# The remainder of a position moved to GpSimd, and inner activations of the experts turned four tiles at a time

## The chip, the cores and the metric

The kernel runs on 8 cores of one Trainium2 chip. Each core computes one element of the batch on its own; nothing is exchanged. The time is the device time of the slowest core in microseconds.

## The reference

The input `x` has shape (8, 64, 256), the context (8, 1601, 256). Three blocks follow one another, each on a layer norm of the running sum and added to it.

1. A slot attention over the context: the context is normalised and projected to keys and values; in three iterations queries come from the slots, a softmax over the slots weighs the context, and a GRU cell updates the slots.
2. A self-attention over the 64 tokens with 16 heads of 64 and a position term (CoPE):

```
G = sigmoid(sim)
P = min(reversed_cumsum(G), 63)
E = q @ pos_emb
w = P - floor(P)
sim = sim + w * E[ceil(P)] + (1 - w) * E[floor(P)]
out = softmax(sim) @ v
```

3. A feed-forward block of 8 experts, of which each token takes 2:

```
gate_up = einsum('nd,edh->enh', x, gate_up_w)        # h = 2 * 512
hidden  = silu(gate_out) * up_out
expert_out = einsum('enf,efd->end', hidden, down_w)
output = sum over the top 2 of expert_out * normalised probability
```

## The kernel before

Each engine has one program of its own, written out by hand in the order in which it is issued; semaphores tie them together. An instruction that waits holds back everything behind it on its engine. The tokens of a core are 64, so two halves of the 256 features lie on the 128 partitions (`C = 2`).

**Slot attention** (to about 67 us). It isn't touched. GpSimd squares context tiles (L375), takes powers of -1/2 for the norms (L350, L367, L390), makes a table (L382) and the low parts of weights (L357).

**Self-attention, the position ladder** (about 76 to 88 us). For the two halves g of the heads, each 128x256 elements, VectorE scans the gates into positions `pos` (L1330), rounds them (L1338, L1342) and has the whole part as an int16 shift (L1346). The table entries E are then picked without a gather: for each bit 32, 16, 8, 4, 2 of the shift, VectorE makes a mask of that bit (`set_mask`, L1322), copies the table shifted by that bit under the mask (`shift_pick`, L1386) and ScalarE moves the part of the table for the other buffer (`move`, L573). `set_even` (L1327) keeps the shift without its last bit as `even`. The remainder against it, `fr = -even - pos`, is made on VectorE by `rest` (L1351), once for each half, between the first picks (bit 32) and the mask of bit 8. Its number lies between -1 and 1, and its sign says which neighbour of the entry is to be mixed in. At the end, `drops` (L1401) takes differences of neighbouring entries, and `neighbours` (L1406, L1408) multiplies them with max(fr, 0) and min(fr, 0) into `toward`. TensorE adds entry and neighbours into the scores in PSUM by products with the identity (L895). ScalarE, between the moves of bits 32 and 16, copies the values out of PSUM (L578). Fillers on TensorE (`idle`, L637) stand in the places where it would wait; the second run of them waits for the pick of bit 4.

**Experts** (from about 99 us). The order on TensorE is: up products of experts 0, 1, 2 and the turn of expert 0; then for e from 0 to 7 the up products of e+3, the turn of e+1, the down products of e. `up` (L970) multiplies the 64 tokens with 512 columns for each half of the features, results in PSUM bank e % 3. ScalarE takes the tanh of the gate half (L614), VectorE makes twice the silu (L1461) and multiplies it with the token's share and the up half into `hid[:, e % 2]` (L1478). `turn_hidden` (L978) transposes its two tiles of 128x128 into PSUM, ScalarE copies them to `hidT[:, e % 2]` (`take_hidden`, L608), and `down` (L987) multiplies them with the down weights and adds all experts up in one PSUM tile. A product into `hid` waits until the turn of two experts earlier has read its half.

The weights of the experts are loaded by SyncE's queue well ahead of their use; the change doesn't touch any transfer. GpSimd's queue has only `ln_scale(1)` (at 69.5 us) and `ln_scale(2)` (at 97.5 us) behind the slot attention.

Of the kernel before, what the change touches and what calls it, by code (L numbers as in the profile page):

```python
# [19 lines left out]
ALU = mybir.AluOpType  # L20
# [19 lines left out]
def perceiver_program(nc, d, shapes):  # L40
# [15 lines left out]
    with ExitStack() as ctx:  # L56
# [118 lines left out]
        def over(words, dt=F32):  # L175
# [36 lines left out]
        hid = over(2 * FH).rearrange("p (k n) -> p k n", k=2)  # L212
        hidT = over(2 * C * P).rearrange("p (k c n) -> p k c n", k=2, c=C)

# [20 lines left out]
            o_full y_full x3T_done logits_full e2_in e2_out  # L235
            up_full th_done sg_done hid_done hT_full hT_done down_done y_done mask_made step""".split()
        S = {n: sem(n) for n in names}
# [10 lines left out]
         aT_done, o_full, y_full, x3T_done, logits_full, e2_in, e2_out,  # L248
         up_full, th_done, sg_done, hid_done, hT_full, hT_done, down_done, y_done, mask_made, step) = (S[n] for n in names)

# [26 lines left out]
        UP = [bank[:, k, :] for k in range(UPS)]  # L277
        HT = [bank[:, 3 + k, 0:C * P] for k in range(2)]
        OUT = bank[:, 5, 0:P]
# [52 lines left out]
        def _(pool):  # L332
# [52 lines left out]
            for s in range(ITERS):  # L385
# [12 lines left out]
                else:  # L398
# [3 lines left out]
                    for k in range((s - 1) * C, s * C):  # L402
                        low_weights(k)
            ln_scale(1)

            ln_scale(2)
# [3 lines left out]
        def _(act):  # L410
# [194 lines left out]
            act.activation(x3T, T, ACT.Copy).then_inc(x3T_done, 1)  # L605
            def take_hidden(e):
                act.wait_ge(hT_full, e + 1)
                act.activation(hidT[:, e % 2].rearrange("p c n -> p (c n)"), HT[e % 2], ACT.Copy).then_inc(hT_done, 1)  # L608

            for e in range(E):  # L610
                act.wait_ge(up_full, e + 1)
                if e > 1:
                    act.wait_ge(sg_done, e - 1)
                act.activation(th[:, e % 2], UP[e % UPS][:, 0:FH], ACT.Tanh, scale=0.5).then_inc(th_done, 1)  # L614
                if e == 0:
                    act.wait_ge(e2_in, 1)
                    act.activation(top[:, 3:4], top[:, 2:3], ACT.Exp).then_inc(e2_out, 1)
                if e > 1:
                    take_hidden(e - 2)
            take_hidden(E - 2)  # L620
            take_hidden(E - 1)


        @block.tensor
        def _(pe):
# [348 lines left out]

            def turn_hidden(e):
                pe.wait_ge(hid_done, e + 1)
                for j in range(C):
                    last = pe.transpose(HT[e % 2][:, j * P:(j + 1) * P], hid[:, e % 2, j * P:(j + 1) * P], ident)  # L978
                last.then_inc(hT_full, 1)

            def down(e):

                pe.wait_ge(hT_done, e + 1)
                for f in range(F // P):
                    h, j = divmod(f, C)
                    for c in range(C):
                        last = pe.matmul(OUT[c * N:(c + 1) * N], hidT[:, e % 2, j, h * N:(h + 1) * N], dn_of(e)[:, f, c],  # L987
                                         start=(e == 0 and f == 0), stop=(e == E - 1 and f == F // P - 1))
                last.then_inc(down_done, 1)
# [11 lines left out]
            for e in range(E):  # L1001
                if e + UPS < E:
                    up(e + UPS)
                if e + 1 < E:
                    turn_hidden(e + 1)
                down(e)


        @block.vector
        def _(dve):  # L1010
# [336 lines left out]

            def rest(g):

                dve.wait_ge(mask_made, 3)  # L1350
                return dve.scalar_tensor_tensor(fr[:, hv[g]], even[:, hv[g], 0:N], -1.0, pos[:, hv[g]], ALU.mult,  # L1351
                                                ALU.subtract)

            dve.wait_ge(tables_made, 5)
# [33 lines left out]
            for g in range(2):  # L1388
                shift_pick(0, g)
            half(0, rest)  # L1390
            half(1, rest)
            for i in range(1, len(BITS)):
# [6 lines left out]
            def drops(g):  # L1399
                dve.wait_ge(picked, end + g + 1)  # L1400
                return dve.tensor_tensor(drop[:, hv[g], 1:], tab[:, 0, hv[g], 0:N], tab[:, 0, hv[g], 1:], ALU.subtract)  # L1401

            def neighbours(g):

                dve.wait_ge(half_step[g], half_steps[g])
                dve.scalar_tensor_tensor(toward[:, 0, hv[g]], fr[:, hv[g]], 0.0, drop[:, hv[g], 0:N], ALU.max,  # L1406
                                         ALU.mult).then_inc(up_done, 1)
                dve.scalar_tensor_tensor(toward[:, 1, hv[g]], fr[:, hv[g]], 0.0, drop[:, hv[g], 1:], ALU.min,  # L1408
                                         ALU.mult).then_inc(down_part, 1)
# [61 lines left out]
            for e in range(E):  # L1471
                k = e % 2
                if e:
                    twice_silu(e)
                dve.wait_ge(sg_done, e + 1)
                if e > 1:
                    dve.wait_ge(hT_full, e - 1)
                dve.scalar_tensor_tensor(hid[:, k], sg[:, k], share[:, e:e + 1], UP[e % UPS][:, FH:2 * FH], ALU.mult,  # L1478
                                         ALU.mult).then_inc(hid_done, 1)
# [68 lines left out]
```

## Time and profile before

| | |
|---|---|
| median of 2 runs | 130.2 us (128.73 and 131.67) |
| profiled execution | 128.63 us |
| its span on the slowest core (core 4) | 126.8 us |
| spans of the 8 cores | 124.5 to 126.8 us |
| busy: PE | 113.4 us (89%) |
| busy: DVE | 73.9 us (58%) |
| busy: ACT | 56.0 us (44%) |
| busy: POOL | 20.7 us (16%) |
| chain of waits by engine | PE 53%, issue 25%, DVE 17%, ACT 2% |

PE is TensorE's products, PEld its weight loads, DVE is VectorE, ACT is ScalarE, POOL is GpSimd. Many of PE's busy microseconds are fillers (L637, 28.5 us), so its share doesn't tell where the time is set; the stages have to be looked at one by one. The times of rows are microseconds from the start of the span, durations in the forms "ns" are marked so. A merged row (x2, x8) covers instructions that run on from one to the next.

### The profile page before, as it was taken

What the parts mean: (1) busy time and instruction counts of PE and PEld (TensorE: products, weight loads), DVE (VectorE), ACT (ScalarE), POOL (GpSimd) and SP (SyncE); (2) the same over time, 40 slices, a digit from 0 to 9 for tenths busy, and PEclk for the clock granted to TensorE, in tenths of its full rate; (3) what the DMA queues carried; (4) which work ended last, traced back from release to release, by engine and by line L of the source; (5) the groups of instructions that cost most, each with busy time, mean ns of one, the idle gap of its engine ahead of it and who ended that gap; (6) DMA issues with size and microseconds to landing.
All of it is one profiled execution on the core that took longest, in us unless ns stands there. A gap on an engine that the chain in (4) does not pass through costs nothing.

```text
span 126.8 us, 3237 instructions; the slowest of 8 cores (124.5 to 126.8 us)
## 1 busy us (share of the span) xinstructions
PE 113.4 (89%) x1299; PEld 72.5 (57%) x1299; DVE 73.9 (58%) x256; ACT 56.0 (44%) x177; POOL 20.7 (16%) x31
## 2 busy tenths in 40 slices
PE   6999964999998889896998999949889999999992
PEld 2547844559967776496653593417374324555571
DVE  5277698684573982759556229999724583322310
ACT  4003899865353994359940225260530124222220
POOL 4023156400002109230480000000001000000000
PEclk9999997699899999999999999999999999999999
DMA  1999999899999994000003999998000000000000
GB/s 33 212 259 279 333 369 348 292 342 360 333 305 363 327 337 164 3 5 0 5 0 114 315 292 305 279 306 362 25 0 0 5 0 0 0 0 0 8 0 21
DMA packets 4927, 21.24 MB, mean 168 GB/s; under 512 B 942, under 2 KB 1457, under 8 KB 3505
## 3 DMA queue, kind: packets, MB, share of 16 engines
q1 hardware_dynamic: 4767, 20.78, 50.7%
q10 hardware_dynamic: 146, 0.26, 0.7%
q8 instruction: 10, 0.16, 0.6%
q14 instruction: 4, 0.03, 0.1%
HBM read 20.97 MB, written 0.07 MB: 166 GB/s over the span
## 4 chain that ended last, share of the span: by engine, by line
PE 53%; issue 25%; DVE 17%; ACT 2%; POOL 1%; POOLq 0%; DVEq 0%
PE bank L970 11%; PE bank L637 7%; PE bank L987 6%; PE bank L630 6%; PE bank L789 6%; PE bank L676 5%; PE bank L757 2%; PE bank L978 2%; PE bank L658 2%; DVE e L1114 2%; DVE mx L1120 2%; DVE arena L1236 1%; DVE e L1161 1%; PE bank L719 1%; PE bank L666 1%
## 5 line engine op out<-in xcount | busy, mean ns | idle before, releaser
L637 PE MATMUL bank<-idle 128*128 128x512 f16 x104 | 28.5, 411 | 3.4 <-DVE arena L1386 1.7
L637 PEld LDWEIGHTS bank<-idle 128*128 128x128 f16 x104 | 10.1, 107 | 15.6 <-issue 4.5
L472 ACT ACTIVATE e<-e,shift,rinv 128x64 f32<-128x64 f32 x31 | 13.2, 428 | 1.0 <-DVE shift L1127 1.0
L789 PE MATMUL bank<-arena,e 128*64 128x129 f32 x156 | 9.9, 279 | 2.2 <-DVE e L1161 2.2
L630 PE MATMUL bank<-q,arena 128*128 128x64 f16 x234 | 8.8, 199 | 2.7 <-DVE arena L1236 2.6
L789 PEld LDWEIGHTS bank<-arena,e 128*64 128x64 f32 x156 | 8.6, 137 | 3.3 <-DVE e L1161 3.0
L357 POOL TENSOR_TENSOR aqk<-aqk 128x1024 f16<-128x1024 f32 x4 | 8.4, 2130 | 11.7 <-ACT aqk L464 5.9
L630 PEld LDWEIGHTS bank<-q,arena 128*128 128x128 f16 x234 | 8.0, 102 | 3.5 <-DVE arena L1236 3.1
L614 ACT ACTIVATE arena<-bank 128x256 f32<-128x256 f32 x8 | 3.1, 384 | 15.4 <-PE bank L970 15.4
L1461 DVE SCALAR_TENSOR_TENSOR arena<-arena,bank 128x256 f32<-128x256 f32 x8 | 3.4, 420 | 10.7 <-ACT arena L614 10.7
L350 POOL TENSOR_TENSOR ln_r<-ln_var,minus_half 128x1 f32<-128x1 f32 x3 | 1.7, 554 | 35.2 <-DVE ln_var L1029 35.2
L970 PE MATMUL bank<-gu_early,arena 128*64 128x512 f32 x32 | 7.3, 597 | 0.0
L676 PE MATMUL bank<-arena 128*128 128x512 f32 (+1 forms) x16 | 6.3, 551 | 0.0
L630 PE MATMUL bank<-h,arena 128*128 128x64 f16 x108 | 4.9, 193 | 1.2 <-DVE h L1226 0.9
L472 ACT ACTIVATION_READ_ACCUMULATOR e<-e,shift,rinv 128x1 f32 x31 | 5.8, 187 | 0.0
L630 PEld LDWEIGHTS bank<-h,arena 128*128 128x128 f16 x108 | 4.1, 98 | 2.6 <-DVE h L1226 1.9
L1114 DVE TENSOR_TENSOR e<-bank,rb 128x256 f32<-128x256 f32 (+1 forms) x7 | 3.1, 447 | 3.5 <-ACT rb L452 2.4
L1236 DVE TENSOR_TENSOR arena<-bank,arena 128x512 f16<-128x512 f32 (+1 forms) x7 | 4.4, 647 | 1.2 <-ACT arena L418 1.2
L390 POOL TENSOR_TENSOR hr<-hms,minus_half 64x1 f32<-64x1 f32 x3 | 1.6, 545 | 21.0 <-DVE hms L1091 21.0
L676 PEld LDWEIGHTS bank<-arena 128*128 128x128 f32 x16 | 3.3, 217 | 2.6 <-issue 2.5
L1161 DVE TENSOR_TENSOR e<-e,rw 128x256 f32<-128x256 f32 (+2 forms) x12 | 4.5, 375 | 0.4
L573 ACT ACTIVATE arena<-arena 128x132 f32<-128x132 f32 (+3 forms) x8 | 2.6, 370 | 4.7 <-DVE arena L1386 4.7
(201 smaller groups left out, 221.0 us busy)
## 6 DMA issues: line engine op xcount, KB each, us to landing
gu_early<-in_gu SPq DMA_DIRECT2D x4, 1024.0 KB, 22.6
aqk<-in_aqk SPq DMA_DIRECT2D x1, 2048.0 KB, 19.1
dn_early<-in_dn SPq DMA_DIRECT2D x4, 512.0 KB, 23.1
aqk<-in_gu SPq DMA_DIRECT2D x2, 1024.0 KB, 10.6
arena<-in_gu SPq DMA_DIRECT2D x2, 1024.0 KB, 13.1
arena<-in_ctx_main SPq DMA_DIRECT2D x3, 516.0 KB, 8.7
av<-in_av SPq DMA_DIRECT2D x1, 1024.0 KB, 22.0
wo<-in_wo SPq DMA_DIRECT2D x1, 1024.0 KB, 21.7
```

The lines of the kernel that those rows point to most:

```text
L357: pool.tensor_tensor(aqk16[:, w, 1, c], aqk32[:, w, c], aqk16[:, w, 0, c], ALU.subtract).then_inc(aw_lo, 1)
L472: ins = act.activation(e32[:, t], e32[:, t], ACT.Exp, scale=rinv[:, t:t + 1], bias=shift[:, t:t + 1], accum_out=sm[:, t:t + 1])
L630: ins = pe.matmul(out, stat(a, c), mov(b, c), start=(first and i == 0), stop=(last and i == len(todo) - 1))
L637: pe.matmul(bank[:, b, :], idle16[:, 0:P], idle16[:], start=True, stop=True)
L676: last = pe.matmul(out, wv[:, o, e * P:(e + 1) * P], wihT[:, o, g0:g1], start=(o == 0), stop=(o == C - 1))
L789: last = pe.matmul(U[c * N:(c + 1) * N], e32[:, t], X[:, t, c], start=(t == 0), stop=(t == MT - 1))
L970: last = pe.matmul(UP[e % UPS][h * N:(h + 1) * N], x3T[:, c * N:(c + 1) * N], gu_of(e)[:, c, h].rearrange("p g n -> p (g n)"), start=(c == 0),
L987: last = pe.matmul(OUT[c * N:(c + 1) * N], hidT[:, e % 2, j, h * N:(h + 1) * N], dn_of(e)[:, f, c], start=(e == 0 and f == 0), stop=(e == ...
L1114: dve.tensor_tensor(e32[:, t0:t1], SC[k], rb[:].unsqueeze(1).broadcast_to([P, t1 - t0, N]), ALU.mult).then_inc(sc_read, 1)
L1161: dve.tensor_tensor(e32[:, t0:t1], e32[:, t0:t1], bc(rw[:, t0:t1]), ALU.mult).then_inc(a_done, 1)
L1236: dve.tensor_tensor(XT16[:, 1, :, t0 * P:t1 * P], XTP[g], XT16[:, 0, :, t0 * P:t1 * P], ALU.subtract).then_inc(XT_lo, 1)
L1461: dve.scalar_tensor_tensor(sg[:, e % 2], th[:, e % 2], 1.0, UP[e % UPS][:, 0:FH], ALU.add, ALU.mult).then_inc(sg_done, 1)
```

## The change

It has two parts.

**The remainder.** GpSimd makes it, in four instructions behind `ln_scale(1)`: it waits for `even` (`mask_made` of 3), casts each half of it from int16 into `fr` and adds `pos` to each. `rest` is gone from VectorE. The sign of `fr` is now the other one, so `drops` subtracts the other way round and `neighbours` takes min and max in each other's place; it waits for `rest_made`.

**The turns.** `turns` groups the experts as (0, 1), (2, 3), (4, 5), (6), (7). One turn of a pair transposes four tiles into one PSUM bank, and ScalarE copies all of them at once into `hidT`, which has room for four experts now and lies on the memory of `toward`. A turn of a pair waits for both of its `hid`. The order on TensorE becomes: up 0, 1, 2, turn (0, 1); up 3, down 0; up 4, down 1, turn (2, 3); up 5, down 2; up 6, down 3, turn (4, 5); up 7, down 4, turn (6); down 5, turn (7); down 6; down 7.

```diff
@@ -210,7 +210,7 @@
         th = over(2 * FH).rearrange("p (k n) -> p k n", k=2)
         sg = over(2 * FH).rearrange("p (k n) -> p k n", k=2)
         hid = over(2 * FH).rearrange("p (k n) -> p k n", k=2)
-        hidT = over(2 * C * P).rearrange("p (k c n) -> p k c n", k=2, c=C)
+        hidT = toward.rearrange("p k t n -> p (k t n)").rearrange("p (k c n) -> p k c n", k=4, c=C)
 
 
         in_x, in_wqk, in_cols, in_iw, in_wv, in_wih, in_whh = (
...
@@ -275,7 +275,9 @@
 
         UPS = 3
         UP = [bank[:, k, :] for k in range(UPS)]
-        HT = [bank[:, 3 + k, 0:C * P] for k in range(2)]
+        HT = [bank[:, 3 + k, 0:2 * C * P] for k in range(2)]
+        turns = ((0, 1), (2, 3), (4, 5), (6,), (7,))
+        turn_of = [k for k, pair in enumerate(turns) for _ in pair]
         OUT = bank[:, 5, 0:P]
 
         parts = ((0, TA // 2), (TA // 2, TA), (TA, MT))
...
@@ -402,6 +404,13 @@
                     for k in range((s - 1) * C, s * C):
                         low_weights(k)
             ln_scale(1)
+
+            pool.wait_ge(mask_made, 3)
+            for g in range(2):
+                pool.tensor_copy(fr[:, hv[g]], even[:, hv[g], 0:N]).then_inc(even_cast, 1)
+            for g in range(2):
+                pool.wait_ge(even_cast, g + 1)
+                pool.tensor_tensor(fr[:, hv[g]], pos[:, hv[g]], fr[:, hv[g]], ALU.add).then_inc(rest_made, 1)
 
             ln_scale(2)
 
...
@@ -603,9 +612,11 @@
 
             act.wait_ge(ln_turned, 3)
             act.activation(x3T, T, ACT.Copy).then_inc(x3T_done, 1)
-            def take_hidden(e):
-                act.wait_ge(hT_full, e + 1)
-                act.activation(hidT[:, e % 2].rearrange("p c n -> p (c n)"), HT[e % 2], ACT.Copy).then_inc(hT_done, 1)
+            def take_hidden(k):
+                act.wait_ge(hT_full, k + 1)
+                e0, many = turns[k][0] % 4, len(turns[k])
+                act.activation(hidT[:, e0:e0 + many].rearrange("p k c n -> p (k c n)"), HT[k % 2][:, 0:many * C * P],
+                               ACT.Copy).then_inc(hT_done, 1)
 
             for e in range(E):
                 act.wait_ge(up_full, e + 1)
...
@@ -615,10 +626,10 @@
                 if e == 0:
                     act.wait_ge(e2_in, 1)
                     act.activation(top[:, 3:4], top[:, 2:3], ACT.Exp).then_inc(e2_out, 1)
-                if e > 1:
-                    take_hidden(e - 2)
-            take_hidden(E - 2)
-            take_hidden(E - 1)
+                if e in (2, 4, 6):
+                    take_hidden(e // 2 - 1)
+            take_hidden(3)
+            take_hidden(4)
 
 
         @block.tensor
...
@@ -972,19 +983,21 @@
                                          stop=(c == C - 1))
                 last.then_inc(up_full, 1)
 
-            def turn_hidden(e):
-                pe.wait_ge(hid_done, e + 1)
-                for j in range(C):
-                    last = pe.transpose(HT[e % 2][:, j * P:(j + 1) * P], hid[:, e % 2, j * P:(j + 1) * P], ident)
+            def turn_hidden(k):
+                pe.wait_ge(hid_done, turns[k][-1] + 1)
+                for i, e in enumerate(turns[k]):
+                    for j in range(C):
+                        last = pe.transpose(HT[k % 2][:, (i * C + j) * P:(i * C + j + 1) * P],
+                                            hid[:, e % 2, j * P:(j + 1) * P], ident)
                 last.then_inc(hT_full, 1)
 
             def down(e):
 
-                pe.wait_ge(hT_done, e + 1)
+                pe.wait_ge(hT_done, turn_of[e] + 1)
                 for f in range(F // P):
                     h, j = divmod(f, C)
                     for c in range(C):
-                        last = pe.matmul(OUT[c * N:(c + 1) * N], hidT[:, e % 2, j, h * N:(h + 1) * N], dn_of(e)[:, f, c],
+                        last = pe.matmul(OUT[c * N:(c + 1) * N], hidT[:, e % 4, j, h * N:(h + 1) * N], dn_of(e)[:, f, c],
                                          start=(e == 0 and f == 0), stop=(e == E - 1 and f == F // P - 1))
                 last.then_inc(down_done, 1)
 
...
@@ -1001,9 +1014,11 @@
             for e in range(E):
                 if e + UPS < E:
                     up(e + UPS)
-                if e + 1 < E:
-                    turn_hidden(e + 1)
                 down(e)
+                if e in (1, 3):
+                    turn_hidden((e + 1) // 2)
+                elif e in (4, 5):
+                    turn_hidden(e - 1)
 
 
         @block.vector
...
@@ -1345,12 +1360,6 @@
             def shifts(g):
                 return dve.tensor_scalar(shift16[:, hv[g]], fl[:, hv[g]], -1.0, MAGIC, ALU.mult, ALU.add)
 
-            def rest(g):
-
-                dve.wait_ge(mask_made, 3)
-                return dve.scalar_tensor_tensor(fr[:, hv[g]], even[:, hv[g], 0:N], -1.0, pos[:, hv[g]], ALU.mult,
-                                                ALU.subtract)
-
             dve.wait_ge(tables_made, 5)
             dve.wait_ge(pads_made, 3)
             dve.wait_ge(gate_tanh, 1)
...
@@ -1387,8 +1396,6 @@
 
             for g in range(2):
                 shift_pick(0, g)
-            half(0, rest)
-            half(1, rest)
             for i in range(1, len(BITS)):
                 if i + 1 < len(BITS):
                     set_mask(i + 1)
...
@@ -1398,14 +1405,15 @@
 
             def drops(g):
                 dve.wait_ge(picked, end + g + 1)
-                return dve.tensor_tensor(drop[:, hv[g], 1:], tab[:, 0, hv[g], 0:N], tab[:, 0, hv[g], 1:], ALU.subtract)
+                return dve.tensor_tensor(drop[:, hv[g], 1:], tab[:, 0, hv[g], 1:], tab[:, 0, hv[g], 0:N], ALU.subtract)
 
             def neighbours(g):
 
                 dve.wait_ge(half_step[g], half_steps[g])
-                dve.scalar_tensor_tensor(toward[:, 0, hv[g]], fr[:, hv[g]], 0.0, drop[:, hv[g], 0:N], ALU.max,
+                dve.wait_ge(rest_made, g + 1)
+                dve.scalar_tensor_tensor(toward[:, 0, hv[g]], fr[:, hv[g]], 0.0, drop[:, hv[g], 0:N], ALU.min,
                                          ALU.mult).then_inc(up_done, 1)
-                dve.scalar_tensor_tensor(toward[:, 1, hv[g]], fr[:, hv[g]], 0.0, drop[:, hv[g], 1:], ALU.min,
+                dve.scalar_tensor_tensor(toward[:, 1, hv[g]], fr[:, hv[g]], 0.0, drop[:, hv[g], 1:], ALU.max,
                                          ALU.mult).then_inc(down_part, 1)
 
             def largest(g):
...
@@ -1474,7 +1482,7 @@
                     twice_silu(e)
                 dve.wait_ge(sg_done, e + 1)
                 if e > 1:
-                    dve.wait_ge(hT_full, e - 1)
+                    dve.wait_ge(hT_full, turn_of[e - 2] + 1)
                 dve.scalar_tensor_tensor(hid[:, k], sg[:, k], share[:, e:e + 1], UP[e % UPS][:, FH:2 * FH], ALU.mult,
                                          ALU.mult).then_inc(hid_done, 1)
             dve.wait_ge(down_done, E)
```

## Rows read from the trace of the kernel before

**Rows 1.** Chain of waits, experts: start us, length us, what.

```profile
106.98 0.37 PE bank L978 x2
...
107.35 1.02 PE bank L987 x16
...
108.37 1.72 PE bank L970 x8
...
110.09 0.37 PE bank L978 x2
...
122.57 1.92 PE bank L987 x32
```

**Rows 2.** Timeline, one period of the experts: start, length (us), engine, instruction.

```profile
108.09 0.25 PEld L970 LDWEIGHTS bank<-aqk,arena 128*64 128x64 f32 x4
108.20 1.89 PE L970 MATMUL bank<-aqk,arena 128*64 128x512 f32 x8
...
110.02 0.20 PEld L978 LDWEIGHTS bank<-const,arena 128*128 128x128 f32 x2 [0.81 <-issue]
110.02 0.44 PE L978 MATMUL bank<-const,arena 128*128 128x128 f32 x2
```

**Rows 3.** Timeline of the position ladder, VectorE and ScalarE.

```profile
80.96 0.29 DVE L1327 TENSOR_SCALAR arena<-arena 128x520 int16<-128x520 int16 x1
...
81.57 0.75 DVE L1351 SCALAR_TENSOR_TENSOR arena<-arena 128x256 f32<-128x256 int16 x2
...
81.94 0.57 ACT L578 ACTIVATE arena<-bank 128x512 f32<-128x512 f32 x1
...
83.06 0.64 ACT L573 ACTIVATE arena<-arena 128x196 f32<-128x196 f32 x2 [0.55 <-DVE arena L1386]
...
83.52 0.74 DVE L1386 COPY_PREDICATED arena<-arena 128x228 f32<-128x228 int16 x2
...
85.44 0.78 DVE L1386 COPY_PREDICATED arena<-arena 128x252 f32<-128x252 int16 x2 [0.21 <-ACT arena L573]
```

**Rows 4.** Timeline of TensorE, turning of the context.

```profile
13.93 1.09 PE L705 MATMUL bank<-const,arena 128*128 128x128 f32 x8
```

**Rows 5.** Timeline, first turn of the experts.

```profile
104.03 0.48 DVE L1478 SCALAR_TENSOR_TENSOR arena<-arena,bank 128x256 f32<-128x256 f32 x1
...
104.67 0.44 PE L978 MATMUL bank<-const,arena 128*128 128x128 f32 x2
```

**Rows 6.** Groups of GpSimd by line: busy us, mean ns, idle before.

```profile
L367 POOL TENSOR_TENSOR rinv<-ms_eps,minus_half 128x4 f32<-128x4 f32 x2 | 2.1, 1047 | 0.2
...
L382 POOL TENSOR_TENSOR rr<-rinv,rb 128x256 f32<-128x256 f32 x2 | 1.2, 613 | 1.6 <-ACT rb L452 1.6
...
L336 POOL TENSOR_SCALAR_AFFINE_SELECT const<-ones 128x128 f32<-128x128 f32 x1 | 0.3, 288 | 0.0
```

**Rows 7.** Timeline at 9 us on core 4, then L1087 on core 0.

```profile
9.24 1.23 POOL L375 TENSOR_TENSOR aqk<-arena 128x256 f32<-128x256 f32 x2 [2.04 <-DMA arena<-in_ctx_main]
...
9.29 0.72 DVE L1087 TENSOR_TENSOR h<-h 128x128 f16<-128x128 f32 x1
...
9.93 0.63 DVE L1246 TENSOR_SCALAR h_ws<-h 128x128 f32<-128x128 f32 x1
...
L1087 DVE TENSOR_TENSOR h<-h x1: 293/293/293, 8.2 to 8.2; 128x128 f16<-128x128 f32 x1
```

**Rows 8.** Timeline of TensorE, two standstills.

```profile
20.77 1.78 PE L630 MATMUL bank<-q,arena 128*128 128x64 f16 x30 [2.05 <-DVE arena L1236]
...
84.97 1.47 PE L637 MATMUL bank<-idle 128*128 128x512 f16 x6 [1.73 <-DVE arena L1386]
```

**Rows 9.** Stretches of TensorE: busy us, granted clock, DMA share, GB/s.

```profile
16.00:18.00 2.00, 1.22 (x20) 1.00 1.10 374
...
21.00:24.00 3.00, 3.00 (x32) 0.50 0.89 300
...
84.00:90.00 6.00, 4.93 (x21) 1.00 0.72 281
```

More of the change, by code:

```diff
@@ L235, in perceiver_program @@
             o_full y_full x3T_done logits_full e2_in e2_out
-            up_full th_done sg_done hid_done hT_full hT_done down_done y_done mask_made step""".split()
+            even_cast rest_made up_full th_done sg_done hid_done hT_full hT_done down_done y_done mask_made step""".split()
         S = {n: sem(n) for n in names}
@@ L248, in perceiver_program @@
          aT_done, o_full, y_full, x3T_done, logits_full, e2_in, e2_out,
-         up_full, th_done, sg_done, hid_done, hT_full, hT_done, down_done, y_done, mask_made, step) = (S[n] for n in names)
+         even_cast, rest_made, up_full, th_done, sg_done, hid_done, hT_full, hT_done, down_done, y_done, mask_made, step) = (S[n] for n in names)
         heads_done = [sem(f"heads_done{g}") for g in range(2)]
```

## The prediction

> **What bounds the kernel now.** I read the chain of waits first, from its end. From 104.7 us on it never leaves TensorE: for every expert it shows a turn of 0.37 us, the down products in 1.02 us and the up products in 1.72 us, and the period from one turn to the next is 110.09 - 106.98 = 3.11 us [rows 1]. So the stage of the experts pays for every nanosecond of TensorE and for nothing else. The timeline of one period shows where TensorE loses time: the up products follow the down products with their weights loaded ahead (load at 108.09, product at 108.20), but at the turn (110.02) the load and the product start together, nothing loaded ahead [rows 2].
>
> Then I read the self-attention on VectorE. From the even part at 80.96 to the last conditional copies at 85.44 it works almost without a gap: masks, copies (L1386), and in between the two remainders (L1351), 0.75 us the pair; the only idle piece is 0.21 us ahead of the last copies [rows 3]. The shift table on ScalarE follows each copy. What comes behind (products into the scores, maximum, exponentials) waits for the end of this ladder, so a shift of the ladder moves the end of the kernel one for one.
>
> **The turns.** Eight turns of two transposes become three of four and two of two. What a turn costs beside the products: the chain gives the up products 1.72 us an expert. Two experts' down products in a row, 32 records, are 1.92 us [rows 1]; the last record's own latency is in it (a record is 0.27 us, the spacing a fifth of that), so about 0.86 us each. 3.11 - 1.72 - 0.86 = 0.53 us for a turn of two. Two transposes more: two take 0.44 us here [rows 2] and eight take 1.09 in the turning of the context [rows 4], so (1.09 - 0.44) / 3 = 0.22 us for two. Three turns less save 3 x (0.53 - 0.22) = 0.93 us. Bounds: with the 1.02 us that the chain gives the down products behind a turn, a turn is 0.37 us, and 3 x (0.37 - 0.22) = 0.45 us are saved; if nothing of the 0.37 us comes back elsewhere, 1.1 us. I take 0.93, as the 1.02 us holds the start behind the turn, which goes with it.
>
> The change makes a step that the trace lacks: the up products followed directly by the down products, five times. Nearest is down to up, 64-column weights on both sides, loaded ahead, so nothing; on the far side up to turn, 1.82 us from start to start [rows 2] against 1.72, so 0.1 us. I take nothing, because the weights have the same shape as in the nearer row; the upper bound is 5 x 0.1 = 0.5 us. The Trainium skill (TensorEngine Tiling (Array Packing), Key Properties) says that changing the tiling mode drains TensorE. By it up to down is free as both are in the same mode, and the rows at the turn agree.
>
> Waits that could take the place of this: the first turn now needs the inner activations of expert 1, which end at 104.03 + 0.48 = 104.51 us, and the turn starts at 104.67 [rows 5]: 0.1 us to spare after the signal, so 0 to 0.1 us. Walked through, the others have room. An expert's tanh, silu and product (0.48 us the last [rows 5], the others at most that, so some 1.4 us) follow its up products, and for expert 3 TensorE has 0.86 + 1.72 + 0.86 us of products in between, as for expert 5. Expert 4's product on VectorE waits for the second turn, but the third turn is four product blocks away. Expert 6's waits for the third, with 1.72 + 0.86 us of cover. ScalarE's copy of four turned tiles (0.57 us for 512 columns, as L578 [rows 3]) lies beside up products of 1.72 us. If that cover were gone the copy would cost 0.57 us each time. The scratch of the turned tiles lies on that of the attention, which was read last a whole projection earlier: nothing.
>
> **The remainder.** Taken off VectorE: two instructions, 0.75 us in the pair; the next mask could be issued at 81.57, where the first remainder is now. The gain is cut by ScalarE: its copy of the values holds it until 81.94 + 0.57 = 82.51 us [rows 3], so the second move of the table starts at 82.53 in place of 83.06. Without anything else the gain is 0.55 us. The signs turned in the drops and the minimum and maximum that change places cost nothing. VectorE's two new waits ahead of the neighbours replace two ahead of the old remainders; they stand behind the last copies (85.44), and GpSimd is done before 84 (below). GpSimd's queue holds nothing behind its new work but the scale of the last layer norm, for which it now waits idle.
>
> Added on GpSimd: two casts and two sums. A sum of 128x256 is 0.61 us. A cast isn't shown; a select of one input over half the columns takes 0.29 us [rows 6]. I take 0.45, between that and its double, as a fixed part needn't double; ends 0.30 and 0.61 (a cast has one input less than a sum). In sum 2.12 us, from 81.33 (the even part is ready at 81.25).
>
> They aren't free for VectorE. At 9.24 us GpSimd starts two products of 128x256 that take 1.23 us together. VectorE's subtraction of two SBUF tiles, started at 9.29, takes 0.72 us; on core 0, where the two didn't meet, it takes 0.293. The next one, a scalar operation from SBUF to SBUF at 9.93, takes 0.63 us and ends 0.09 us after GpSimd [rows 7]. So an instruction of VectorE waited for GpSimd's running one to end, then ran its last 0.16 us, while GpSimd went on to its next with hardly a delay, and the next of VectorE waited again. VectorE gets one instruction for each of GpSimd's.
>
> Put on the ladder: cast 0 ends at 81.78, and the mask that waits for it at 81.94. Cast 1 ends at 82.28, copy (1,0) 0.25 us later (over 0.16, as it has more columns than the subtraction). Sum 0, held up some 0.12 us by that copy, ends at 83.01, copy (1,1) at 83.26. Sum 1 ends at 83.74, the next mask at 83.90. Copy (2,0) then starts at 83.92 against 83.52 before [rows 3]: **0.4 us lost**, where 0.55 were to be had. Bounds: casts of 0.30 us make it 0.1 us lost, casts of 0.61 make it 0.7.
>
> What the copies do beside GpSimd no row shows, only a subtraction and a scalar operation. The Trainium skill (SBUF — State Buffer, Who interferes with whom) says that VectorE with two SBUF inputs, or in a two-port mode, and GpSimd shut each other out for a whole instruction. By that rule mask and copy both wait and the loss of 0.4 us stands; rows 7 agree for the two kinds that they hold.
>
> **The sum.** The profiled execution took 128.63 us (span 126.8). 128.63 - 0.93 + 0.4 = **128.1 us**, 0.4% less. Of the two runs shown one is at 128.73, the other at 131.67; their median 130.2 lies 1.6 above the profiled one, and I stay with the latter.
>
> **Rivals.**
> 1. The clock, which ends on the slow side. TensorE stands still ahead of the fillers at 84.97 for 1.73 us [rows 8], waiting for copy (3,0); with the ladder 0.4 later, that is 2.1. Ahead of 20.77 us it stood for 2.05 us [rows 8], and after that ran at 0.50 of the clock (1.2 GHz) from 21 to 24, while after the 1.73 us it stayed at 1.00 [rows 9]. If it falls here, half of some 3.2 us is lost on the products that the scores wait for: +1.6, 129.7 us. It decides from a standstill near 2.05 us. Against it: ahead of the 2.05 us TensorE was itself half idle (busy 1.22 of 2 us from 16 to 18 [rows 9]), while ahead of the fillers at 84.97 a longer run of fillers (22 of them, L890) keeps it busy. Chance 0.12.
> 2. Copies aren't held up, only masks: copy (2,0) starts near 83.1, 0.4 us gained; 128.63 - 0.93 - 0.4 = 127.3. Chance 0.10.
> 3. GpSimd and VectorE don't meet, or the ladder has the full gain of 0.55: 127.15. Rows 7 speak against. Chance 0.08.
> 4. The step from up to down costs its 0.1 us five times: 128.6, no change. Chance 0.07.
> 5. A cast is far dearer, as the power of 4 elements at 1.05 us shows what GpSimd can take [rows 6]: twice 0.6 more, 129.3. The balance tips from 0.72 us a cast. Chance 0.05.
>
> My own case has the remaining 0.58; its own range, from the bounds of the cast and of the turns, is 127.6 to 128.9. With the rivals the range is 126.9 to 129.8. A difference of 2% (2.6 us), about what a measurement of this kernel tells from no change, is reached by none of the sums; I leave 0.07 for faster (both gains larger than the rows bound) and 0.08 for slower (the clock rival together with dear casts gives 130.9, and comes near), 0.85 for within.
>
> **What would show it.** In the profile after: five groups of L978-like transposes, of four, four, four, two and two, and the stage from the first turn to the output 0.9 us shorter. Casts of some 0.45 and sums of 0.61 us on GpSimd from 81.3; the mask and the two copies beside them stretched from 0.29 and 0.38 to 0.4 to 0.8 us; the last copies 0.4 later. Wrong would be: copies at 0.38 us beside GpSimd, a granted clock under 1.00 between 84 and 90, TensorE waiting for VectorE's activations ahead of a turn.

## The result, and the profile after

The changed kernel takes 129.58 us (median of 38 runs), the kernel before 128.97 us (median of 37 runs, those shown above among them). The ratio is 1.005, with a 95% interval of 1.0031 to 1.0069: **slower by half a percent**, where 0.4% faster was forecast. The time lies inside the stated range, the direction is wrong. The profiled execution took 129.35 us, its span 127.2. Medians are of all executions; ratios, and medians and means of spans, leave out those in which the cores of one die ran over 1% longer at a lower clock.

The chain of waits of the changed kernel, the stage of the experts (columns as in [rows 1]):

```profile
106.08 0.58 PE bank L990 x4
106.67 1.87 PE bank L981 x8
108.54 0.87 PE bank L1000 x16
109.41 1.72 PE bank L981 x8
111.13 0.87 PE bank L1000 x16
112.00 0.59 PE bank L990 x4
...
123.01 1.92 PE bank L1000 x32
124.93 0.02 issue
124.95 0.29 DVE y_out L1489
```

L990 is the turn, L981 the up products, L1000 the down products. A turn of four tiles is 0.59 us long, one of two was 0.37 [rows 1]: the second pair costs the 0.22 us of the forecast. Down products behind up products take 0.87 us where they took 1.02 behind a turn; the up products behind a turn take 1.87 in place of 1.72, so the 0.15 us of starting behind a turn are paid once for two experts. Each pair saves 0.15 us of turns and 0.15 us of starts. From the first turn to the output's addition it is 106.01 to 124.95 us, 18.94; before it was 104.67 [rows 5] to 124.51, 19.84. The turns save 0.90 us, nearly the 0.93 that was worked out. They sit in the stage that ends last.

Now the position ladder (timeline of core 5, the slowest; start, length, engine, instruction; a row of one instruction comes from a narrower window):

```profile
80.56 0.29 DVE L1342 TENSOR_SCALAR arena<-arena 128x520 int16<-128x520 int16 x1
...
80.92 0.80 POOL L410 CAST arena<-arena 128x256 f32<-128x256 int16 x2 [11.29 <-DVE arena L1342]
...
81.16 0.30 DVE L1337 TENSOR_SCALAR arena<-arena 128x520 int16<-128x520 int16 x1
...
81.52 0.45 DVE L1395 COPY_PREDICATED arena<-arena 128x196 f32<-128x196 int16 x1
...
81.68 1.64 POOL L413 TENSOR_TENSOR arena<-arena 128x256 f32<-128x256 f32 x2
...
81.86 0.91 DVE L1395 COPY_PREDICATED arena<-arena 128x196 f32<-128x196 int16 x1
...
82.67 0.81 DVE L1337 TENSOR_SCALAR arena<-arena 128x520 int16<-128x520 int16 x1
...
83.40 0.72 DVE L1395 COPY_PREDICATED arena<-arena 128x228 f32<-128x228 int16 x2
...
84.84 2.55 PE L648 MATMUL bank<-idle 128*128 128x512 f16 x6 [2.00 <-DVE arena L1395]
...
89.83 0.42 DVE L1421 TENSOR_REDUCE arena<-bank 128x4 f32<-128x256 f32 x1 [1.75 <-PE bank L906]
```

From the even part (L1342) to copy (2,0) it is 83.40 - 80.56 = 2.84 us; before, 83.52 - 80.96 = 2.56 [rows 3]. So 0.28 us are lost, 0.4 were forecast. VectorE and GpSimd take turns as worked out: copy (1,1) starts at 81.86 behind sum 0 (81.68 to 82.51) and ends at 82.77, 0.26 us behind it; the mask starts at 82.67 and ends at 83.48, 0.15 behind the end of sum 1 (83.32).

The last two rows are what turns the gain into a loss. Six fillers (L648) take 2.55 us where they took 1.47 [rows 8], and VectorE waits 1.75 us for the products into the scores. TensorE ran at half its clock; its stretches on core 5 (busy us, granted clock, DMA share, GB/s):

```profile
84.00:86.00 2.00, 1.16 (x4) 0.77 1.03 416
86.00:88.00 2.00, 2.00 (x6) 0.50 0.84 340
88.00:90.00 2.00, 2.00 (x10) 0.88 0.05 20
```

The page shows it in slices 26 and 27 of its clock row, counted from 0 (tenths of full speed, 9 is the highest digit):

```profile
PEclk9999996798899999999999999985999999999999
```

Before, this stretch is at 1.00 on all eight cores ([rows 9] shows core 4). After, it falls to 0.50 (1.2 GHz) on six of eight; on core 2, one of the two that stay at 1.00, the first maximum comes 7.81 us behind the even part. Ahead of it TensorE stands still for 2.00 us, which were 1.73. From the even part to the first maximum it is 9.27 us on core 5 against 7.53 before: 0.28 from the ladder, 1.46 from the clock.

In sum, on a core with the fall: 128.63 + 0.28 + 1.46 - 0.90 = 129.47 us; the profiled execution has 129.35. That it fits to 0.1 us is partly luck: core 5 reaches its even part 0.40 us earlier than core 4 did before (80.56 and 80.96), and between the span of the slowest core and the device time lie 2.15 us (129.35 - 127.2) where before there were 1.83 (128.63 - 126.8). The two nearly cancel.

The same shows in all executions. The median span of the slowest core is 127.45 us against 127.1 (53 executions of the kernel before, taken beside the experiments), 0.35 longer; the other 0.27 us of the 0.6 between the medians lie outside the spans, 2.10 us against 1.83. Averaged over all eight cores the spans are 125.84 against 125.48, 0.36 us longer, where the trace gives 0.28 - 0.90 + 1.46 x 6/8 = 0.48.

### The profile page after: what moved, and what is told of

Same layout as the page of the kernel before. It is cut to its first block, busy times and chain, and to the rows that moved or that the text cites. A ratio compares the mean times of both kernels' runs of the same rounds, so it can differ in the third digit from the quotient of the medians.

```text
span 127.2 us, 3236 instructions; the slowest of 8 cores (124.2 to 127.2 us)
## 1 busy us (share of the span) xinstructions
PE 113.5 (89%) x1299; PEld 73.7 (58%) x1299; DVE 74.3 (58%) x254; ACT 55.8 (44%) x174; POOL 23.1 (18%) x35
## 4 chain that ended last, share of the span: by engine, by line
PE 55%; DVE 21%; issue 16%; ACT 3%; POOL 3%; POOLq 0%; DVEq 0%
PE bank L981 11%; PE bank L641 8%; PE bank L648 7%; PE bank L800 6%; PE bank L1000 6%; PE bank L687 5%; PE bank L768 2%; DVE e L1129 2%; DVE mx L1135 2%; PE bank L990 2%; PE bank L669 2%; DVE arena L1251 1%; DVE e L1176 1%; POOL arena L413 1%; DVE arena L1345 1%
## 5 line engine op out<-in xcount | busy, mean ns | idle before, releaser
L648 PE MATMUL bank<-idle 128*128 128x512 f16 x104 | 29.6, 423 | 3.6 <-DVE arena L1395 2.0
L648 PEld LDWEIGHTS bank<-idle 128*128 128x128 f16 x104 | 10.3, 109 | 16.4 <-issue 5.3
L981 PE MATMUL bank<-gu_early,arena 128*64 128x512 f32 x32 | 7.3, 597 | 0.0
L1000 PEld LDWEIGHTS bank<-dn_early,arena 128*64 128x64 f32 x64 | 3.8, 137 | 2.3 <-issue 2.3
```

The costliest lines, as they stand in the source:

```text
L648: pe.matmul(bank[:, b, :], idle16[:, 0:P], idle16[:], start=True, stop=True)
L981: last = pe.matmul(UP[e % UPS][h * N:(h + 1) * N], x3T[:, c * N:(c + 1) * N], gu_of(e)[:, c, h].rearrange("p g n -> p (g n)"), start=(c == 0),
L1000: last = pe.matmul(OUT[c * N:(c + 1) * N], hidT[:, e % 4, j, h * N:(h + 1) * N], dn_of(e)[:, f, c], start=(e == 0 and f == 0), stop=(e == ...
```

## The experiments

The theory: the turns save their 0.9 us, the remainder on GpSimd costs 0.28 us of ladder because the two engines shut each other out, and the standstill that it lengthens from 1.73 to 2.00 us drops TensorE's clock, 1.46 us more. The rivals: the clock fell by chance or by something else than the standstill; the turns lose their gain again; the ladder is longer for another reason than GpSimd.

**One part at a time.** First the turns alone, with `rest` back on VectorE (the drops and neighbours have their old signs again):

```diff
-            pool.wait_ge(mask_made, 3)
-            for g in range(2):
-                pool.tensor_copy(fr[:, hv[g]], even[:, hv[g], 0:N]).then_inc(even_cast, 1)
...
+            half(0, rest)
+            half(1, rest)
```

> The new turns alone, the remainder back on VectorE as before. Theory (clock): the turns save 0.9 us of TensorE and the standstill ahead of the second run of fillers stays at 1.73 us, so the clock stays at 1.00 from 84 to 90 us on all cores: 0.9 us faster than before, ratio 0.993. Rival (the turns themselves cost: their saving is lost in some wait or in the spread over the cores): ratio 1.000 or above, though the stage of the experts is 0.9 us shorter on one core.

Measured: ratio 0.9908 (0.9875 to 0.9942), 127.99 us. The standstill is 1.73 us and the clock 1.00 from 84 to 90 us on all cores. The chain of waits:

```profile
105.39 0.59 PE bank L983 x4
...
124.26 0.29 DVE y_out L1489
```

That is 18.87 us, as in the changed kernel's chain (106.08 to 124.95); in the chain of the kernel before it was 19.77 (104.74 to 124.51). The turns keep their gain; the rival falls.

Then the remainder on GpSimd alone, with turns, copies and order on TensorE as before:

```diff
-        turns = ((0, 1), (2, 3), (4, 5), (6,), (7,))
...
             for e in range(E):
                 if e + UPS < E:
                     up(e + UPS)
+                if e + 1 < E:
+                    turn_hidden(e + 1)
                 down(e)
-                if e in (1, 3):
-                    turn_hidden((e + 1) // 2)
-                elif e in (4, 5):
-                    turn_hidden(e - 1)
```

> The remainder on GpSimd alone, turns as before. Theory (clock): ladder 0.28 us longer, standstill 2.00 us, granted clock at 0.50 for some 3 us on most cores, 1.46 us lost there; the slowest of eight cores has nearly always lost it: 1.5 to 1.7 us slower than before, ratio 1.012 to 1.013. Rival (only the ladder costs, the clock was chance in that one execution): 0.3 us slower, ratio 1.002.

Measured: ratio 1.0106 (1.0064 to 1.0147), 130.11 us, so 1.1 us and not 1.5 to 1.7. The standstill is 2.00 us, and the clock falls on five of eight cores. I took the fall as paid in full by the slowest of eight. Averaged over the eight cores the spans are 126.70 us against 125.59, 1.11 longer, and 0.28 + 1.46 x 5/8 is 1.19: with three cores free of the fall, part of it shows. In the profiled execution the slowest, core 2 with 128.8 us, has the fall; cores 5 and 6, which haven't, have 127.2 and 127.5.

**The standstill by itself.** Only the number of fillers changes; no instruction waits for them.

```diff
-            idle(3, 22)
+            idle(3, 20)
```

> The kernel before with 20 instead of 22 fillers behind the values: the standstill grows from 1.73 to 2.15 us, nothing else changes, no instruction waits for these fillers. Theory (clock): the clock falls to 0.50 around 85 us on at least six of eight cores and the products into the scores end 1.5 us later: ratio 1.010 to 1.012. Rival (the standstill is harmless): ratio 1.000.

Measured: ratio 1.0140 (1.0118 to 1.0162), 130.64 us, a little above the expected 1.012, which the interval holds. This is the kernel before in all its work, with two instructions less. On core 4, whose even part is at 79.86 us:

```profile
88.84 0.42 DVE L1413 TENSOR_REDUCE arena<-bank 128x4 f32<-128x256 f32 x1 [1.75 <-PE bank L895]
```

8.98 us from the even part to the maximum against 7.53: the clock costs 1.45 us with neither GpSimd's work nor the new turns there. The standstill is 2.15 to 2.17 us, and the clock falls on all eight cores. Core 0's stretches:

```profile
82.00:84.00 2.00, 2.00 (x9) 0.71 0.68 244
84.00:86.00 2.00, 2.00 (x6) 0.50 0.03 10
```

In the changed kernel the same edit the other way:

```diff
-            idle(3, 22)
+            idle(3, 24)
```

> The changed kernel with 24 instead of 22 fillers behind the values (0.43 us more of them), so the standstill is 1.57 instead of 2.00 us and nothing else moves. Theory (clock): the clock stays at 1.00 there on all cores, the 1.46 us come back, the ladder's 0.28 us stay: 0.6 us faster than the kernel before, ratio 0.995, 1.2 to 1.4 us faster than the changed one. Rival (the clock falls from VectorE's and GpSimd's joint work, or from the DMA, and not from TensorE standing still): the clock still falls, ratio stays at 1.005.

Measured: ratio 0.9980 (0.9967 to 0.9993), 128.61 us. The standstill is 1.57 us, and the clock stays at 1.00 on all eight cores. From the even part to the maximum it is 87.73 - 79.92 = 7.81 us on core 0, which is 7.53 + 0.28, with the 1.46 us gone. GpSimd's and VectorE's work and the transfers are those of the changed kernel, so the rival that puts the fall down to them is out:

```profile
79.92 0.29 DVE L1342 TENSOR_SCALAR arena<-arena 128x520 int16<-128x520 int16 x1
...
87.73 0.42 DVE L1421 TENSOR_REDUCE arena<-bank 128x4 f32<-128x256 f32 x1 [0.29 <-PE bank L906]
```

The time came back by 1.0 us, not by the expected 1.2 to 1.4. Averaged over the eight cores the spans are 124.83 us against 125.84 with 22 fillers, 1.01 shorter, about 1.46 x 6/8 = 1.10: two of eight cores had nothing to give back. The ratio stands at 0.998 and not at 0.995; the rest is taken up below.

**GpSimd and VectorE.** The changed kernel without GpSimd's work in the ladder. It leaves the remainder out, zeros stand for it, so its output isn't the reference's:

```diff
-            pool.wait_ge(mask_made, 3)
+            pool.wait_ge(h_turned, 1)
             for g in range(2):
-                pool.tensor_copy(fr[:, hv[g]], even[:, hv[g], 0:N]).then_inc(even_cast, 1)
...
+                pool.memset(fr[:, hv[g]], 0.0).then_inc(rest_made, 1)
```

> The changed kernel without any work of GpSimd in the ladder: the remainder is left out, a zero stands for it, written by a memset long before. VectorE runs exactly the instructions of the changed kernel. Theory (the two engines shut each other out): the mask and the copies fall back to 0.30 and 0.38 us, from the even part to the first maximum it is 7.53 - 0.55 = 7.0 us (7.8 in the kernel with 24 fillers), the standstill 1.2 us, the clock stays: about 1.4 us faster than before, ratio 0.989. Rival (the ladder is longer for the order of its instructions or the new waits, not for GpSimd): still 7.8 us, ratio 0.998.

Measured: ratio 0.9923 (0.9881 to 0.9965), 127.97 us, above the expected 0.989 but with it inside the interval. The ladder on core 4:

```profile
79.22 0.29 DVE L1339 TENSOR_SCALAR arena<-arena 128x520 int16<-128x520 int16 x1
79.43 0.51 DVE L1392 COPY_PREDICATED arena<-arena,bank 128x132 f32<-128x132 int16 x2
79.83 0.29 DVE L1334 TENSOR_SCALAR arena<-arena 128x520 int16<-128x520 int16 x1
80.18 0.67 DVE L1392 COPY_PREDICATED arena<-arena 128x196 f32<-128x196 int16 x2
80.74 0.29 DVE L1334 TENSOR_SCALAR arena<-arena 128x520 int16<-128x520 int16 x1
81.13 0.74 DVE L1392 COPY_PREDICATED arena<-arena 128x228 f32<-128x228 int16 x2
...
86.11 0.42 DVE L1418 TENSOR_REDUCE arena<-bank 128x4 f32<-128x256 f32 x1 [0.29 <-PE bank L903]
```

The same instructions of VectorE, in the same order: the pair of copies of 196 columns takes 0.67 us, beside GpSimd it ran from 81.52 to 82.77, 1.25 us; the mask behind it 0.29 in place of 0.81. From the even part to the maximum 86.11 - 79.22 = 6.89 us, against 7.81 with GpSimd's work. So 0.92 us is what GpSimd takes from VectorE there; 0.64 were to be had without it (0.55 in the forecast). The standstill is 1.08 us, and the clock stays at 1.00 on all eight cores.

The other way round, GpSimd's four instructions beside a ladder that keeps its own remainders (the edit against the kernel with the turns alone):

```diff
+            pool.wait_ge(mask_made, 3)
+            for g in range(2):
+                pool.tensor_copy(lg[:, hv[g]], even[:, hv[g], 0:N]).then_inc(even_cast, 1)
+            for g in range(2):
+                pool.wait_ge(even_cast, g + 1)
+                pool.tensor_tensor(lg[:, hv[g]], pos[:, hv[g]], lg[:, hv[g]], ALU.add).then_inc(rest_made, 1)
...
-            idle(3, 22)
+            idle(3, 26)
```

> The new turns with the remainder on VectorE as before, and beside it GpSimd's two casts and two sums, the same shapes at the same place, into a tile that isn't read. 26 fillers, so that the clock is no matter. Theory: GpSimd's work alone adds what it adds in the changed kernel, 0.55 + 0.28 = 0.8 us less what falls on the remainders' own time: even part to maximum 8.1 to 8.5 us against 7.53, two of VectorE's instructions of 0.38 us and one mask stretched to 0.7 to 0.9; ratio 0.997 to 1.000. Rival (no meeting of the engines): 7.53 us, ratio 0.991.

Measured: ratio 1.0014 (0.9983 to 1.0046), 129.23 us, just above the expected 1.000, which the interval holds. The ladder on core 4:

```profile
79.90 0.29 DVE L1342 TENSOR_SCALAR arena<-arena 128x520 int16<-128x520 int16 x1
...
80.26 0.94 POOL L410 CAST arena<-arena 128x256 f32<-128x256 int16 x2 [11.28 <-DVE arena L1342]
...
80.51 0.96 DVE L1366 SCALAR_TENSOR_TENSOR arena<-arena 128x256 f32<-128x256 int16 x2
...
81.16 1.63 POOL L413 TENSOR_TENSOR arena<-arena 128x256 f32<-128x256 f32 x2
...
81.58 0.63 DVE L1337 TENSOR_SCALAR arena<-arena 128x520 int16<-128x520 int16 x1
...
82.13 1.18 DVE L1401 COPY_PREDICATED arena<-arena 128x196 f32<-128x196 int16 x2
...
88.51 0.42 DVE L1429 TENSOR_REDUCE arena<-bank 128x4 f32<-128x256 f32 x1 [0.29 <-PE bank L906]
```

88.51 - 79.90 = 8.61 us, 1.08 more than 7.53 and a little over the expected 8.1 to 8.5: GpSimd's work that nobody uses costs VectorE 1.08 us. The remainders themselves are stretched too, from 0.75 to 0.96 us. With 26 fillers the standstill is 1.94 us, and the clock stayed at 1.00 on all eight cores.

**The standstill at 20 us.** The kernel before has another fall of the clock, ahead of which TensorE stands still for 2.05 us [rows 8, 9]. If a filler helps at 85 us, it should help there. In the kernel with the turns alone:

```diff
                     turn_context(6)
+                    idle(2, 8)
                     scores(s, 2)
```

> The new turns alone, with 8 more fillers (1.7 us) where TensorE stands still for 2.04 us ahead of the last scores of the first iteration (at 18.3 to 20.8 us). Theory (a standstill of some 2 us lowers the clock, wherever it is): the clock stays at 1.00 from 20 to 24 us; of the 1.6 us that half the clock costs there TensorE gets back what it paces, so 0.5 to 1.5 us less than with the turns alone, ratio 0.980 to 0.987. Rival (the stretch ahead of it, half idle, lowers the clock anyway, or VectorE paces this stage): ratio 0.991, clock near 0.58 from 20 to 24 us.

Measured: ratio 0.9839 (0.9800 to 0.9879), 126.79 us. The clock from 20 to 24 us is at 1.00 on all eight cores; with the turns alone that held on one. Core 1 of this kernel (stretches as in [rows 9]):

```profile
16.00:18.00 2.00, 1.22 (x22) 1.00 1.03 328
...
20.00:24.00 4.00, 3.68 (x39) 1.00 0.97 334
```

From 16 to 18 us TensorE is busy for 1.22 us here, as much as on core 4 of the kernel before [rows 9], and the clock doesn't fall: the half idle stretch ahead of the standstill isn't enough for the fall. And with two more ahead of `scores(s, 1)`:

> As the one before, with two more fillers (0.43 us) in the standstill of 0.56 us ahead of the scores before those. Theory: if the clock fell for the half idle stretch from 14 to 18 us, it stays with this one, and not with the 8 alone: ratio 0.980 to 0.987. Rival (VectorE paces this stage, or the fillers delay the products): ratio 0.991 or above.

Measured: ratio **0.9809** (0.9764 to 0.9855), 126.61 us. The eight were enough to hold the clock, and whether the two more add anything the intervals don't tell. Core 0 of the kernel with ten early fillers, and below it core 0 with the turns alone:

```profile
14.00:18.00 4.00, 3.65 (x47) 1.00 1.05 355
18.00:20.00 2.00, 1.68 (x32) 1.00 1.08 325
20.00:24.00 4.00, 4.00 (x20) 1.00 0.94 324
```

```profile
14.00:18.00 4.00, 1.75 (x30) 0.99 1.03 360
18.00:20.00 2.00, 1.53 (x29) 0.50 1.03 317
20.00:24.00 4.00, 4.00 (x15) 0.83 0.97 330
```

This version beats both kernels, the changed one and the one before. Two more kernels take it apart. The ten early fillers in the kernel before:

> The kernel before with the ten early fillers and nothing else. Theory (the two gains add up): the turns' 0.9 us are missing against the turns with ten fillers, ratio 0.988, the clock at 1.00 from 20 to 24 us on all cores. Rival (the gain of the early fillers came with the turns): 1.000.

Measured: ratio 0.9914 (0.9882 to 0.9946), 127.51 us, clock 1.00 from 20 to 24 us on all cores. The fillers gain by themselves; with the turns' 0.9908 the product is 0.982, and both together have 0.981. The gains add up. The last kernel is the changed one with 24 fillers and the ten early ones:

> The changed kernel with 24 fillers behind the values and the ten early fillers, so that the clock neither falls at 20 us nor at 85 us. Against the turns alone with the same ten fillers it differs by GpSimd's remainder only. Theory: by the ladder's 0.28 us, so a ratio to the kernel before of 0.983 where the other has 0.981. Rival (the remainder on GpSimd costs more than the ladder shows, as the 0.6 us between the medians of the turns alone and of the changed kernel with 24 fillers could say): 0.986 or above.

Measured: ratio 0.9872 (0.9807 to 0.9937), 127.17 us. The value is the rival's, but the interval holds both 0.983 and 0.986, so this doesn't decide.

**Where the rest lies.** By its trace the remainder on GpSimd costs 0.28 us where the clock is held; the medians differ by 0.6 us (128.61 against 127.99, and 127.17 against 126.61). Averaged over the eight cores, the spans differ by 0.22 us (124.83 against 124.61) and by 0.29 (123.67 against 123.38): the ladder's 0.28. Another quarter of a microsecond lies outside the spans. From the slowest core's span to the device time it is, as the median of each kernel's executions:

| kernel | `rest` on VectorE | GpSimd works in the ladder | us outside the span |
|---|---|---|---|
| before | yes | no | 1.83 |
| turns alone | yes | no | 1.82 |
| turns, ten early fillers | yes | no | 1.85 |
| both remainders | yes | yes | 1.74 |
| changed | no | yes | 2.10 |
| remainder on GpSimd alone | no | yes | 2.08 |
| changed, 24 fillers | no | yes | 2.08 |
| changed, 24 fillers, ten early | no | yes | 2.07 |
| no remainder | no | no | 2.09 |

The other three kernels with `rest` on VectorE have 1.82 to 1.85. So the 0.25 us or so go with the kernels in which `rest` is taken out of VectorE's program, and not with what GpSimd does in the ladder. No trace shows this time, and why it is there stays open. So does whether the slowest of eight adds to the difference.

## Why the prediction was wrong

- **The turns.** Forecast -0.93 us with 0.45 to 1.1 as bounds, measured -0.90. Up products followed by down products cost nothing extra: after, the down weights are loaded at 107.94 us, under the last up products, and the down products take 0.87 us. The first turn wasn't held up by expert 1's activations, which end 0.16 us ahead of it. At a turn (L990) and behind it (L981) load and products start together. The Trainium skill (TensorEngine Tiling (Array Packing), Key Properties) says that changing the tiling mode drains TensorE. This trace agrees:

```profile
107.94 0.14 PEld L1000 LDWEIGHTS bank<-dn_early,arena 128*64 128x64 f32 x2 [0.29 <-issue]
108.37 1.04 PE L1000 MATMUL bank<-dn_early,arena 128*64 128x128 f32 x16
...
111.93 0.42 PEld L990 LDWEIGHTS bank<-const,arena 128*128 128x128 f32 x4 [0.17 <-issue]
111.93 0.66 PE L990 MATMUL bank<-const,arena 128*128 128x128 f32 x4
...
112.52 0.20 PEld L981 LDWEIGHTS bank<-arena 128*64 128x64 f32 x4 [0.17 <-issue]
112.52 1.94 PE L981 MATMUL bank<-arena 128*64 128x512 f32 x8
```
- **The meeting of GpSimd and VectorE.** Forecast 0.4 us lost, measured 0.28, inside 0.1 to 0.7. A cast is 0.40 to 0.46 us, as taken. The walk through the ladder holds up to the second mask: it ends 2.92 us behind the start of the even part (83.48 - 80.56), where 2.94 was worked out. That it is so close is partly luck, as the casts were a little shorter than taken and the sums longer (0.83 us where 0.73 was taken with the hold-up). The 0.12 us are the last step: copy (2,0) starts 0.08 us before the mask has ended, and I had it 0.02 us behind. Rows 7 showed the rule for two kinds of instructions; the copies behave alike. The Trainium skill (SBUF — State Buffer, Who interferes with whom) says that an instruction of VectorE with two SBUF inputs contends with one of GpSimd that reads SBUF. This trace agrees, with copies of 0.45 and 0.91 us where they take 0.39 to 0.40 without GpSimd's work. Rivals 2 and 3, which had the copies free, are out.
- **The step that failed** is the choice between my case and rival 1. I had the standstill growing to 2.1 us, named the fall of the clock, its place and its price (1.6 us, measured 1.46), and gave it 0.12. What I set against it, that TensorE was half idle ahead of the other standstill and works through ahead of this one, isn't borne out on either side. The 22 fillers ahead of the standstill of 2.00 us didn't keep the clock, which fell to 0.50 on six of eight cores; and at 20 us, with TensorE busy for the same 1.22 of 2 us ahead, filling the standstill kept it at 1.00. So a term of 1.46 us was left at nothing in the sum. The row that it hung on was the 2.05 us beside the 1.73 us [rows 8], and 2.1 lies at the first. The forecast took the nearer row for every other unknown and not for this one.
- **The price of rival 1.** Its sum, 129.7, lies near the measured 129.58, and that is partly luck. Two of eight cores stayed free of the fall, so that 24 fillers in place of 22 gave back 1.0 us and not 1.46; and 0.27 us outside the spans came on top, which no term of the prediction held.
- The difference stayed within 2%, as forecast with 0.85.

## What to carry to other kernels

Work that is moved to GpSimd beside a dense stretch of VectorE isn't gone from VectorE: each of GpSimd's instructions held one of VectorE's until it ended, and 0.75 us taken off came back as 0.92 us of waiting. Before TensorE is made to stand still longer, even by a quarter of a microsecond and off its own path, look for the other standstills of the trace and whether the clock fell behind them. A few fillers there are cheap and can be tried alone. The saving in the stage that ends last, where one engine is the bound, came within 0.03 us of its forecast (0.90 for 0.93); such a part is best timed apart from one that touches waits. Where a difference of medians is larger than the spans account for, look at the device time outside the spans as well.

## What the runs showed that I had not expected

How sharply the fall of the clock at 85 us came with the standstill ahead of it, in one profiled execution of each kernel:

| standstill ahead of the six fillers | cores (of 8) with a granted clock of 0.50 behind it | kernel |
|---|---|---|
| 1.08 us | 0 | no remainder |
| 1.57 us | 0 | changed, 24 fillers |
| 1.73 us | 0 | before; turns alone |
| 1.94 us | 0 | both remainders, 26 fillers |
| 2.00 us | 6 | changed |
| 2.00 us | 5 | remainder on GpSimd alone |
| 2.15 us | 8 | before, 20 fillers |

The kernels differ in what runs ahead of the standstill, too, so this is what happened and no rule; why two and three cores kept the clock behind the same 2.00 us isn't shown. GpSimd's sums were themselves held up, 0.83 us each beside the copies where such an instruction takes 0.61 [rows 6]: the waiting goes both ways.
